# Three of a block's attention pairs run one stage earlier, and the last block's gathers are spread over more of its stage

## The chip, the cores and the metric

One core of one Trainium2 chip. The time is the device time of one execution of the kernel in microseconds (us), the median over several runs; lower is better. Before the change it is 3028.99 us (three runs, 3028.3 to 3031.79).

## What is computed

Eight sequences ("blocks") of 512 tokens with 64 features pass through one tower of three layers. The first embeds tokens and mixes neighbours by a masked distance matrix, then a small network; the second is causal attention with one head. The third, where nearly all the work lies, looks keys and values up in a big table (product keys) and then attends over them, for 8 heads:

```
q = (x @ Wq).reshape(b, n, HEADS, DIM) * DIM ** (-0.5)
kv_scores, indices = _pk(x, Wq_pk, pk_keys)      # 16 best of 64 x 64 keys, per token and head
ind = indices + offsets[None, None, :, None]
k = jnp.einsum('bnhk,bnhkd->bnhd', kv_scores, keys_table[ind])
v = jnp.einsum('bnhk,bnhkd->bnhd', kv_scores, values_table[ind])
sim = jnp.einsum('bihd,bjhd->bhij', q, k)        # causal, softmax, then @ v, and @ Wo at the end
```

Everything is float32; the tables have 4096 rows of 64 for each head, keys and values.

## The kernel before

The work of a block is cut into five kinds, each a generator that yields once per step on every engine (`front`, `top`, `back`, `dense`, `gather`).

- **front(b)**: the first two layers, and the similarities of the product keys.
- **top(b)**: for 4 tiles of 128 tokens the best 16 of each lane, their indices and weights. Most of its work is VectorE's (DVE).
- **dense(b)**: heads 0 to 3 don't gather. For each of 128 chunks of table rows PE spreads a small tile to all keys (two bf16 matmuls, L680 and L695), ScalarE (ACT) takes an exponential (L875), DVE masks it (L1192), and PE multiplies it with the table rows, two matmul records in float32 (L691). After every 32 chunks a head is complete: it goes through `kvT` and `dkv` to the DRAM tensor `kept` (L447).
- **gather**: heads 4 to 7. An item is one tile of 128 tokens of one head, 16 items a block (`ITEMS`). GpSimd (POOL) issues its 16 indirect DMAs (L485) into one of 3 slots (`SLOTS`), ACT scales the 16 rows (L899, beats 0 to 3 of `BEATS` = 6), DVE adds them (L1203, beat 4), and SyncE (SP) writes the sum to `kept` (L456, beat 5). POOL waits for the indices from `top`, and, before an item, until the item three earlier has been scaled. It has no place in the written order: it runs as early as these two waits let it.
- **back(b, part)**: attention over the looked-up keys and values, by pairs of heads (pairs 0 and 1 are the dense heads, 2 and 3 the gathered ones), one pair after another, each in 4 slots of 128 queries, 4 stages a slot. A part starts with a load of the pair (L406, from `kept`), then q (L610) and the transposed k (L495, tile kvp), then per slot scores (L502, L504), maximum (L1028), exponential (L730), reciprocal, scaling (L737), transposes (L495, tile prob), and the product with v (L653); a pair ends with its share of the output matmul (L639). The next pair's load stands at n % NT == 1 of the pair before, its k and q fetches at slots 2 and 3. `load_pair` waits on SP until the buffer's last user is done and until the pair's heads lie in `kept`.

`body_order(c)` writes the one order that all engines but POOL follow. It gives every step a place between 0 and 1 in body c and sorts. Body c holds the 128 dense steps of block c, front c + 2, top c + 1, back c - 1 and gather items: the last 8 of block c in its first half and the first 8 (`LEAD`) of block c + 1 in its second. `even(key, k, lo, hi, rank)` spreads k steps over lo to hi. In bodies 1 to 5 back c - 1 (4 pairs) lies in 0 to 0.52 and the front after it. The end differs:

```
if 0 <= c - 1 < NB - 1:
    line += even(("back", c - 1, 0), len(back_stages(c - 1, 0)), 0.0, BACK_TO if c < NB - 2 else 1.0 if c < NB - 1 else LAST_BACK_AT, 2)
if c == NB - 1:
    line += even(("back", c, 0), len(back_stages(c, 0)), LAST_BACK_AT, 1.0, 2)
if c == NB:
    line += even(("back", c - 1, 1), len(back_stages(c - 1, 1)), 0.1, 1.0, 2)
```

So body 6 has back 5 over its whole length; body 7 has back 6 (4 pairs) in 0 to 0.51, pairs 2, 3 and 0 of block 7 in 0.51 to 1.0, and its 8 items in 0 to 0.5; body 8, the tail, has the last 4 dense steps and pair 1 of block 7.

`Banks` hands the PSUM banks out in that same order, and every wait is on a semaphore counted from it.

Of the kernel before, what the change touches and what calls it, by code (L numbers as in the profile page):

```python
# [14 lines left out]
NB, T, D = 8, 512, 64  # L15
NT = T // P
# [13 lines left out]
ITEMS = NT * GH  # L30
# [5 lines left out]
AHEAD = 3  # L36
HOTS = 2
OUTS = 2
LEAD = 8
FRONT_AT = 0.52  # L40
BACK_TO = 0.52
TOP_TO = 0.97
LAST_BACK_AT = 0.51
BEATS = 6

TOP = ["max_a", "max_b", "at_a", "at_b", "logs", "drop_a", "drop_b", "next_a", "next_b", "nat_a", "nat_b", "cast", "cand", "candi",
# [17 lines left out]
FRONT_X |= {n for n in FRONT if n[:3] in ("qpk", "sim")}  # L64

PARTS = {(b, 0): [0, 1, 2, 3] for b in range(NB)}
PARTS[NB - 1, 0], PARTS[NB - 1, 1] = [2, 3, 0], [1]


def back_stages(b, part):  # L70
# [3 lines left out]
def attention_uses(key, j, slots, heads):  # L74

    n, r = divmod(j, SLOT_STAGES)
    if r == 0 and n < slots:
        for a in range(heads):
            yield key + ("S", n, a), ("S0", "S1")[a if heads == 2 else n % 2]
    if r == 0 and heads == 2 and n >= 2 and (n - 2) % NT == NT - 1:  # L80
        yield key + ("out", (n - 2) // NT), "X"
    if r == 0 and heads == 2 and n < slots - NT and n % NT >= 2:
        yield key + ("kq"[n % NT - 2], n // NT + 1), "X"
    if r in (1, 2) and r <= heads and 1 <= n <= slots:
        yield key + ("T", n - 1, r - 1), "X"
    if r == 3 and 1 <= n <= slots:
        yield key + ("av", n - 1), "X"
# [36 lines left out]
def body_order(c):  # L124

    line = []
    if 0 <= c < NB:
        line += even(("dense",), CHUNKS, 0.0, 1.0, 0)
    if c == NB:
        line += even(("dense",), 4, 0.0, 0.1, 0)  # L130
    if 0 <= c + 2 < NB:
        line += even(("front", c + 2), len(FRONT), FRONT_AT if c > 0 else 0.0, 1.0, 3)
    if 0 <= c + 1 < NB:
        line += even(("top", c + 1), NT * len(TOP), 0.0, TOP_TO, 4)
    if 0 <= c - 1 < NB - 1:
        line += even(("back", c - 1, 0), len(back_stages(c - 1, 0)), 0.0, BACK_TO if c < NB - 2 else 1.0 if c < NB - 1 else LAST_BACK_AT, 2)
    if c == NB - 1:
        line += even(("back", c, 0), len(back_stages(c, 0)), LAST_BACK_AT, 1.0, 2)
    if c == NB:
        line += even(("back", c - 1, 1), len(back_stages(c - 1, 1)), 0.1, 1.0, 2)  # L140
    if 0 <= c < NB:
        line += even(("gather",), BEATS * (ITEMS - LEAD), 0.0, 1.0 - LEAD / ITEMS, 1)
    if 0 <= c + 1 < NB:
        line += even(("gather",), BEATS * LEAD, 1.0 - LEAD / ITEMS, 1.0, 1)
    return [key for _, _, key in sorted(line, key=lambda e: e[:2])]


# [67 lines left out]
def tower(nc, d, out):  # L215
    ctx = ExitStack()
    with ctx:
# [116 lines left out]

        PAIR_AT = {}
        for b in range(NB):
            for part in range(2):
                for n, p in enumerate(PARTS.get((b, part), [])):
                    PAIR_AT[b, part, n] = (len(PAIR_AT), p)

# [16 lines left out]
        def _(sp):  # L357
# [51 lines left out]
            def back(b, part):  # L409
                load_pair(b, part, 0)  # L410
                for _ in range(4):
                    yield 0
                pairs = len(PARTS[b, part])
                for j in range(attention_stages(NT * pairs)):
                    n, r = divmod(j, SLOT_STAGES)
                    if r == 0 and n % NT == 1 and n // NT + 1 < pairs:
                        load_pair(b, part, n // NT + 1)
                    if j == attention_stages(NT * pairs) - 1 and (b, part + 1) not in PARTS:
                        sp.wait_ge(y_ready, b + 1)
                        sp.dma_start(out[b, :, :].rearrange("(t p) n -> p t n", p=P), y[:, :, :]).then_inc(y_out, 16)  # L420
                    yield 0
# [42 lines left out]
        @block.gpsimd  # L464
        def _(pool):
            def gather_embeddings(b):
                pool.wait_ge(ids_in, b * 16 + 16)
                if b:
                    at.wait_full(pool, "front", b - 1, "nbr")
                for t in range(NT):  # L470
                    pool.indirect_dma_start(emb[:, t, :], None, d["embed"], bass.IndirectOffsetOnAxis(ids[:, t:t + 1], 0)).then_inc(emb_in, 16)  # L471

            gather_embeddings(0)
            gather_embeddings(1)
            for G in range(NB * ITEMS):
                b, t, h = item(G)
                if G % ITEMS == LEAD + 2 and b + 2 < NB:
                    gather_embeddings(b + 2)
                if h % 2 == 0:
                    pool.wait_ge(idx_ready, (b * NT + t) * (GH // 2) + h // 2 + 1)  # L480
                if G >= SLOTS:
                    pool.wait_ge(scaled, G - SLOTS + 1)
                for s in range(TOPK):
                    k = h * TOPK + s
                    pool.indirect_dma_start(rows[:, G % SLOTS, s, :], None, d["table"],  # L485
                                            bass.IndirectOffsetOnAxis(idx[b % 2][:, t, k:k + 1], 0)).then_inc(rows_in[G % SLOTS], 16)

        @block.tensor
        def _(pe):
# [113 lines left out]
            def back(b, part):  # L603
# [19 lines left out]
                for j in range(attention_stages(N)):  # L623
                    n, r = divmod(j, SLOT_STAGES)
                    if r == 0 and n < N:
                        q, i = slot_pair(b, part, n)
                        if i == 0:
                            at.wait_free(pe, *key, "q", n // NT)
                            at.wait_free(pe, *key, "k", n // NT)
                        scores(key, n, i, 2, qP[q % 2], kP[q % 2])  # L630
                        if n < N - NT and i >= 2:
                            fetch("kq"[i - 2], n // NT + 1)
                    m = n - 2
                    if r == 0 and m >= 0 and m % NT == NT - 1:
                        q, p = PAIR_AT[b, part, m // NT]
                        at.wait_free(pe, *key, "av", m)
                        at.wait_room(pe, *key, "out", m // NT)
                        for t in range(NT):
                            last = mm(at.bank(*key, "out", m // NT)[:, t * D:(t + 1) * D], oT[q % 2][:, t * P:(t + 1) * P],  # L639
                                      w["wo"][:, p * D:(p + 1) * D], start=True, stop=True)  # L640
                        last.then_inc(at.full(*key, "out", m // NT), 1)
                    m = n - 1
                    if r in (1, 2) and 0 <= m < N:
                        pe.wait_ge(back_norm, (base + m) * 2 + r)
                        transposes((*key, "T", m, r - 1), [prob[:, m % 2, r - 1, k * P:(k + 1) * P] for k in range(m % NT + 1)], P)
                    if r == 3 and 0 <= m < N:
                        q, i = slot_pair(b, part, m)
                        at.wait_free(pe, *key, "T", m, 0)
                        at.wait_free(pe, *key, "T", m, 1)
                        at.wait_room(pe, *key, "av", m)  # L650
                        for k in range(i + 1):
                            for a in range(2):
                                last = mm(at.bank(*key, "av", m)[a * D:(a + 1) * D, 0:P], kvp[q % 2][:, k, 1, a, :],  # L653
                                          wide[:, m % 2 * 2 + a, k * P:(k + 1) * P], start=(k == 0), stop=(k == i))
                        last.then_inc(at.full(*key, "av", m), 1)
                    yield 0
# [56 lines left out]
        def _(act):  # L713
# [78 lines left out]
            def back(b, part):  # L792
# [17 lines left out]
                for j in range(attention_stages(N)):  # L810
                    n, r = divmod(j, SLOT_STAGES)
                    m = n - 1
                    if r == 0 and 0 <= m < N:
                        norms(m, m % NT, 2, back_inverse, base + m + 1, back_norm)
                    if r == 0 and n < N - NT and n % NT >= 2:
                        fetch("kq"[n % NT - 2], n // NT + 1)
                    if r == 2 and n < N:
                        exps(key, n, n % NT, 2, back_max, base + n + 1)
                    if r in (1, 2) and 0 <= m < N:
                        i = m % NT  # L820
                        copy((*key, "T", m, r - 1), wide[:, m % 2 * 2 + r - 1, 0:(i + 1) * P], at.bank(*key, "T", m, r - 1)[:, 0:(i + 1) * P])
                    if r == 3 and 0 <= m < N:
                        q, i = slot_pair(b, part, m)
                        copy((*key, "av", m), oT[q % 2][:, i * P:(i + 1) * P], at.bank(*key, "av", m)[:, 0:P])
                    yield 0
# [453 lines left out]
```

## Time and profile before

| | |
|---|---|
| median of three runs | 3028.99 us |
| the profiled execution | 3029.22 us |
| its span, from first to last instruction | 3027.4 us |
| mean granted clock of TensorE | 0.917 of full |
| busy: DVE, PE, POOL, ACT | 85, 78, 69, 65% |
| HBM read and written | 110 GB/s over the span |

The profile lists one execution. A busy time counts an engine's instructions, without waits, semaphores and DMA issues; on PE the records of neighbouring matmuls overlap, so the busy time of a stretch is less than the sum of its groups. "Idle before" is what an engine stood still ahead of a group and what ended it. A row of the view of windows has, in this order: start and end of a stretch (us from the start of the span), its length, the busy time and number of instructions of PE, PEld (weight loads), DVE, ACT and POOL, the granted clock of TensorE as a share of 2.4 GHz, the busy share of the DMA engines, and GB/s. Line numbers are those of the kernel before.

### The profile page before, as it was taken

What the parts mean: (1) busy time and instruction counts of PE and PEld (TensorE: products, weight loads), DVE (VectorE), ACT (ScalarE), POOL (GpSimd) and SP (SyncE); (2) the same over time, 40 slices, a digit from 0 to 9 for tenths busy, and PEclk for the clock granted to TensorE, in tenths of its full rate; (3) what the DMA queues carried; (4) which work ended last, traced back from release to release, by engine and by line L of the source; (5) the groups of instructions that cost most, each with busy time, mean ns of one, the idle gap of its engine ahead of it and who ended that gap; (6) DMA issues with size and microseconds to landing.
All of it is one profiled execution on the core that took longest, in us unless ns stands there. A gap on an engine that the chain in (4) does not pass through costs nothing.

```text
span 3027.4 us, 44387 instructions
## 1 busy us (share of the span) xinstructions
PE 2347.1 (78%) x10661; PEld 1189.0 (39%) x10848; DVE 2568.4 (85%) x9185; ACT 1979.6 (65%) x5169; POOL 2074.0 (69%) x2084
## 2 busy tenths in 40 slices
PE   4543667778878888788878888788878878778897
PEld 2322333334433444344433444344433434334443
DVE  2798689988999999989999899999999999974442
ACT  1234446657866787568866787568866777768764
POOL 1077777777777777777777777777777777777400
PEclk7655789999999999999999999899999999999997
DMA  2022344444444444445444444445444444444321
GB/s 69 28 63 60 95 122 119 112 124 123 120 132 113 127 128 116 122 117 137 118 133 113 127 129 115 121 117 137 119 115 113 131 124 122 119 123 126 105 88 35
DMA packets 440338, 337.49 MB, mean 111 GB/s; under 512 B 184401, under 2 KB 402193, under 8 KB 440081
## 3 DMA queue, kind: packets, MB, share of 16 engines
q1 hardware_dynamic: 372176, 197.46, 23.0%
q0 software_dynamic: 66560, 136.45, 18.0%
q8 instruction: 91, 1.49, 0.2%
q14 instruction: 167, 1.36, 0.1%
q10 hardware_dynamic: 1344, 0.72, 0.1%
HBM read 299.84 MB, written 34.60 MB: 110 GB/s over the span
## 4 chain that ended last, share of the span: by engine, by line
POOL 50%; issue 19%; PE 16%; DVE 12%; ACT 3%; DMA 1%; SPq 0%; DVEq 0%; POOLq 0%; ACTq 0%; another core or an unknown queue 0%
POOL rows L485 49%; PE acc L691 6%; DVE dprob L1192 2%; PE L L680 1%; PE X L495 1%; PE S L502 1%; PE L L695 1%; DVE kvo L1203 1%; PE X L653 1%; DVE hots L1160 1%; DVE besti L1060 1%; ACT turned L899 1%; DVE bestf L1172 1%; POOL emb L471 1%; ACT dprob L875 1%
## 5 line engine op out<-in xcount | busy, mean ns | idle before, releaser
L485 POOL DMA_INDIRECT rows<-in_table,idx x2048 | 2043.3, 998 | 731.1 <-issue 623.4
L691 PE MATMUL acc<-dprob,block_rows 128*128 128x512 f32 x2048 | 1091.6, 618 | 31.7 <-issue 13.6
L1192 DVE SCALAR_TENSOR_TENSOR dprob<-L,dprob 128x512 f32<-128x512 f32 x1024 | 697.5, 682 | 249.6 <-ACT dprob L875 131.9
L875 ACT ACTIVATE dprob<-L 128x512 f32<-128x512 f32 x1024 | 613.8, 600 | 311.7 <-PE L L680 256.9
L899 ACT ACTIVATE turned<-rows,wgt 128x128 f32<-128x128 f32 x2048 | 705.6, 496 | 91.8 <-DMA rows<-in_table,idx 83.7
L680 PE MATMUL L<-tile,spread 128*128 128x512 bf16 x896 | 353.8, 395 | 251.6 <-DVE dprob L1192 246.7
L691 PEld LDWEIGHTS acc<-dprob,block_rows 128*128 128x128 f32 x2048 | 401.0, 199 | 85.7 <-issue 38.0
L695 PE MATMUL L<-tile,spread 128*128 128x512 bf16 x965 | 378.4, 392 | 41.4 <-ACT dprob L875 31.8
L1203 DVE TENSOR_REDUCE kvo<-turned 128x128 f32<-128x2048 f32 x128 | 291.5, 2277 | 22.4 <-ACT turned L899 22.2
L680 PEld LDWEIGHTS L<-tile,spread 128*128 128x128 bf16 x1024 | 103.5, 101 | 518.0 <-DVE dprob L1192 288.5
L669 PE MATMUL X<-ident,hots 128*128 128x128 bf16 x2048 | 167.1, 241 | 124.2 <-DVE hots L1162 86.3
L718 ACT ACTIVATE wide<-X 128x512 f32<-128x512 f32 (+3 forms) x352 | 164.2, 470 | 115.8 <-PE X L495 84.9
L695 PEld LDWEIGHTS L<-tile,spread 128*128 128x128 bf16 x1024 | 102.8, 100 | 311.5 <-issue 230.6
L669 PEld LDWEIGHTS X<-ident,hots 128*128 128x128 bf16 x2048 | 151.5, 151 | 185.9 <-DVE hots L1162 147.8
L1060 DVE FIND_INDEX8 besti<-best,sim 128x8 uint32<-128x64 f32 x1024 | 201.6, 217 | 0.0
L730 ACT ACTIVATE prob<-S,negmax 128x128 f32<-128x128 f32 (+3 forms) x288 | 148.1, 523 | 24.4 <-DVE negmax L1028 13.7
L1160 DVE TENSOR_TENSOR hots<-key_at,best 128x2048 bf16<-128x2048 bf16 x128 | 155.6, 1215 | 6.8 <-PE X L669 6.5
L1162 DVE TENSOR_TENSOR hots<-hots,worth 128x2048 bf16<-128x2048 bf16 x128 | 156.8, 1225 | 4.4
L653 PE MATMUL X<-wide,kvp 128*64 128x128 f32 x1280 | 101.4, 288 | 67.9 <-issue 57.6
L737 ACT ACTIVATE prob<-prob,pinv 128x128 f32<-128x128 f32 (+3 forms) x288 | 146.6, 557 | 9.1 <-DVE pinv L1005 7.3
L495 PE MATMUL X<-ident,prob 128*128 128x128 f32 x720 | 127.9, 283 | 19.8 <-ACT prob L737 19.1
L502 PE MATMUL S<-kP,qP 64*128 64x128 f32 (+3 forms) x576 | 139.8, 510 | 3.5 <-issue 1.1
(143 smaller groups left out, 2907.3 us busy)
## 6 DMA issues: line engine op xcount, KB each, us to landing
block_rows<-in_dense SPq DMA_DIRECT2D x256, 256.0 KB
tile<-split SPq DMA_DIRECT2D x1024, 64.0 KB
rows<-in_table,idx POOLq DMA_INDIRECT x2048
kvp<-kept SPq DMA_DIRECT2D x32, 512.0 KB
split<-stage SPq DMA_DIRECT2D x32, 384.0 KB
rel<-in_rel SPq DMA_DIRECT2D x8, 1024.0 KB
kept<-kvo SPq DMA_DIRECT2D x128, 64.0 KB
kept<-dkv SPq DMA_DIRECT2D x64, 128.0 KB
```

Of the source, the lines that this page charges most:

```text
L485: pool.indirect_dma_start(rows[:, G % SLOTS, s, :], None, d["table"], bass.IndirectOffsetOnAxis(idx[b % 2][:, t, k:k + 1], 0)).then_inc(ro ...
L502: mm(at.bank(*key, "S", n, a)[:, 0:m], q[a * D:(a + 1) * D, i * P:m], k[a * D:(a + 1) * D, 0:m], start=True, stop=False)
L669: last = mm(at.bank(*key, "stair", hd)[:, 0:P], hots[hd % HOTS][:, :, a], ident16[:, :], start=(a == 0), stop=(a == TOPK - 1))
L680: mm(at.bank("L", n)[:, :], spread[:, n % 2, :], tile[:, u % TILES, :], start=True, stop=True).then_inc(at.full("L", n), 1)
L691: mm(acc[:, :], block_rows[:, k % RING, j, :], dprob[v % 3][:, :], start=(v % NCHUNK == 0), stop=(v % NCHUNK == NCHUNK - 1)).then_inc(bloc ...
L695: mm(at.bank("D", n)[:, :], spread[:, 2 + n % 2, :], tile[:, n // 2 % TILES, :], start=True, stop=True).then_inc(at.full("D", n), 1)
L875: fn(dprob[n % 3][:, :], at.bank("L", n)[:, :], ACT.Exp).then_inc(at.free("L", n), 1)
L899: last = fn(turned[:, G % TURNED, :, s], rows[:, G % SLOTS, s, :], ACT.Copy, scale=wgt[b % 2][:, t, h * TOPK + s:h * TOPK + s + 1])
L1060: m[r] = mark(V.max_index(inds(r)[:, lo:lo + 8], vals(r)[:, lo:lo + 8], src(r)))
L1160: done(V.tensor_tensor(hots4, key_at[:, :, :].unsqueeze(1).to_broadcast([P, 2, NK, TOPK]), best16[:, :, hd, :].unsqueeze(2).to_broadcast([ ...
L1192: V.scalar_tensor_tensor(mine[:, :], at.bank("D", v)[:, :], float(TOPK) + 0.5, mine[:, :], ALU.is_gt, ALU.mult).then_inc(at.free("D", v), 1)
L1203: V.tensor_reduce(kvo[:, G % OUTS, :], turned[:, G % TURNED, :, :], AX.X, ALU.add).then_inc(summed, 1)
```

## The change

The end of the order is now written as a table `BACKS`: for body c a list of (block, part, from, to). Three parts of a block are possible instead of two.

```
-LEAD = 8
+LEAD = [8] * NB
+LAST_TO = 0.7
-LAST_BACK_AT = 0.51
+BACKS = {c: [(c - 1, 0, 0.0, BACK_TO)] for c in range(1, NB - 1)}
+BACKS[NB - 2] += [(NB - 2, 0, 0.54, 1.0)]
+BACKS[NB - 1] = [(NB - 2, 1, 0.05, 0.25), (NB - 1, 0, 0.54, 0.72), (NB - 1, 1, 0.74, 1.0)]
+BACKS[NB] = [(NB - 1, 2, 0.1, 1.0)]
...
-PARTS[NB - 1, 0], PARTS[NB - 1, 1] = [2, 3, 0], [1]
+PARTS[NB - 2, 0], PARTS[NB - 2, 1] = [2, 3, 0], [1]
+PARTS[NB - 1, 0], PARTS[NB - 1, 1], PARTS[NB - 1, 2] = [0], [2, 3], [1]
...
+    for b, part, lo, hi in BACKS.get(c, []):
+        line += even(("back", b, part), len(back_stages(b, part)), lo, hi, 2)
+    here = ITEMS - LEAD[c] if 0 <= c < NB else 0
+    ahead = LEAD[c + 1] if 0 <= c + 1 < NB else 0
+    turn = 1.0 - ahead / ITEMS if c < 0 else here / (here + ahead) if c < NB - 1 else LAST_TO
+    line += even(("gather",), BEATS * here, 0.0, turn, 1)
+    line += even(("gather",), BEATS * ahead, turn, 1.0, 1)
```

What that gives, body by body:

| body | before | after |
|---|---|---|
| 1 to 5 | back c - 1 in 0 to 0.52 | the same |
| 6 | back 5 in 0 to 1.0 | back 5 in 0 to 0.52; block 6's pairs 2, 3, 0 in 0.54 to 1.0 |
| 7 | back 6 in 0 to 0.51; block 7's pairs 2, 3, 0 in 0.51 to 1.0; items in 0 to 0.5 | block 6's pair 1 in 0.05 to 0.25; block 7's pair 0 in 0.54 to 0.72, its pairs 2, 3 in 0.74 to 1.0; items in 0 to 0.7 |
| 8 | block 7's pair 1 in 0.1 to 1.0 | the same |

The place of the gather items is unchanged up to body 6. Two small edits hold in all bodies: a following pair's q is fetched in slot 2 and its k in slot 3 (before: k, then q), and its load is issued one slot later:

```
-                    if r == 0 and n % NT == 1 and n // NT + 1 < pairs:
+                    if r == 0 and n % NT == 2 and n // NT + 1 < pairs:
                         load_pair(b, part, n // NT + 1)
...
-                            fetch("kq"[i - 2], n // NT + 1)
+                            fetch("qk"[i - 2], n // NT + 1)
```

The loop that numbers the pairs runs over three parts instead of two, and POOL's `LEAD + 2` becomes `LEAD[b] + 2`, the same value.

## Rows read from the trace of the kernel before

**Rows 1.** The page, busy us of an engine, share of the span, instructions:
```profile
PE 2347.1 (78%) x10661; PEld 1189.0 (39%) x10848; DVE 2568.4 (85%) x9185; ACT 1979.6 (65%) x5169; POOL 2074.0 (69%) x2084
```
**Rows 2.** The page, the chain that ended last, shares by engine:
```profile
POOL 50%; issue 19%; PE 16%; DVE 12%; ACT 3%; DMA 1%; SPq 0%; DVEq 0%; POOLq 0%; ACTq 0%; another core or an unknown queue 0%
```
**Rows 3.** Windows: halves of bodies 5, 6 and 7, then the tail; columns as above:
```profile
2046.80:2217.00 170.20, 145.08 (x784) 76.14 (x797) 160.33 (x599) 138.49 (x381) 129.98 (x133) 0.99 0.46 124
2217.00:2388.20 171.20, 138.24 (x551) 67.18 (x561) 158.78 (x551) 107.86 (x268) 131.57 (x131) 0.95 0.43 115
2388.20:2544.00 155.80, 124.70 (x573) 60.32 (x582) 150.66 (x571) 113.97 (x303) 119.24 (x121) 0.98 0.47 127
2544.00:2699.40 155.40, 124.23 (x600) 61.83 (x610) 145.88 (x519) 111.09 (x294) 119.11 (x120) 0.97 0.46 122
2699.40:2864.80 165.40, 137.45 (x645) 68.36 (x656) 77.71 (x109) 125.53 (x354) 107.62 (x114) 0.95 0.43 117
2864.80:2983.10 118.30, 116.43 (x545) 58.81 (x554) 55.77 (x90) 76.91 (x187) 0.00 (x0) 1.00 0.29 84
2983.10:3027.40 44.30, 23.80 (x106) 14.00 (x104) 5.08 (x10) 15.32 (x43) 0.00 (x0) 0.58 0.08 21
```
**Rows 4.** Waits of POOL, 2046.8 to 2864: total us, times, longest us:
```profile
POOL rows L485 <- issue: 186.5, 612, 0.3
```
**Rows 5.** Groups by line on POOL, body 6, then 2699.4 to 2850:
```profile
L485 POOL DMA_INDIRECT rows<-in_table,idx x240 | 238.8, 995 | 73.1 <-issue 73.1
L485 POOL DMA_INDIRECT rows<-in_table,idx x114 | 107.6, 944 | 34.7 <-issue 34.7
```
**Rows 6.** Timelines of ACT (first, last) and POOL: start, us, instruction, idle before:
```profile
2706.90 1.38 ACT L899 ACTIVATE turned<-rows,wgt 128x128 f32<-128x128 f32 x4 [7.93 <-DMA rows<-in_table,idx]
2840.77 0.94 POOL L485 DMA_INDIRECT rows<-in_table,idx  x1 [0.30 <-issue]
2846.05 1.37 ACT L899 ACTIVATE turned<-rows,wgt 128x128 f32<-128x128 f32 x4
```
**Rows 7.** Groups by line in body 7, 2699.4 to 2983.1:
```profile
L691 PE MATMUL acc<-dprob,block_rows 128*128 128x512 f32 x255 | 132.7, 605 | 3.1 <-issue 1.9 <-DVE dprob L1192 0.9
L695 PE MATMUL L<-tile,spread 128*128 128x512 bf16 x120 | 46.0, 383 | 6.7 <-ACT dprob L875 6.7
L680 PE MATMUL L<-tile,spread 128*128 128x512 bf16 x112 | 43.3, 386 | 1.8 <-DVE dprob L1192 1.7
L495 PE MATMUL X<-ident,prob 128*128 128x128 f32 x140 | 24.3, 274 | 0.4
L502 PE MATMUL S<-kP,qP 64*128 64x128 f32 (+3 forms) x112 | 23.4, 495 | 0.3
L1028 DVE TENSOR_REDUCE negmax<-S 128x2 f32<-128x256 f32 (+3 forms) x28 | 23.0, 822 | 8.9 <-PE S L504 8.8
L653 PE MATMUL X<-wide,kvp 128*64 128x128 f32 x280 | 22.2, 288 | 17.5 <-issue 17.4
L504 PE MATMUL S<-causal,ident 128*128 128x128 bf16 x56 | 8.0, 224 | 0.0
L610 PE MATMUL X<-lnR,wq 64*128 64x512 f32 x14 | 7.9, 641 | 0.0
L639 PE MATMUL X<-wo,oT 128*128 128x64 f32 x56 | 7.3, 273 | 0.0
L495 PE MATMUL X<-ident,kvp 128*128 128x128 f32 x28 | 4.7, 295 | 0.0
```
**Rows 8.** The tile kvp, 2860 to 2900: duration ns min/median/max, first and last start:
```profile
L495 PE MATMUL X<-ident,kvp x8: 272/273/278, 2871.9 to 2888.8; 128*128 128x128 f32 x8
L406 SPq DMA_DIRECT2D kvp<-kept x2: 578/580/583, 2864.5 to 2876.2; - x2
```
**Rows 9.** The tail: a group by line, and a row of DVE's timeline:
```profile
L495 PE MATMUL X<-ident,kvp 128*128 128x128 f32 x4 | 1.1, 435 | 7.1 <-DMA kvp<-kept 7.1
...
2997.54 0.42 DVE L1028 TENSOR_REDUCE negmax<-S 128x2 f32<-128x256 f32 x1 [13.74 <-PE S L504]
```

More of the change, by code:

```diff
@@ L82, in attention_uses @@
     if r == 0 and heads == 2 and n < slots - NT and n % NT >= 2:
-        yield key + ("kq"[n % NT - 2], n // NT + 1), "X"
+        yield key + ("qk"[n % NT - 2], n // NT + 1), "X"
     if r in (1, 2) and r <= heads and 1 <= n <= slots:
@@ L134, in body_order @@
         line += even(("top", c + 1), NT * len(TOP), 0.0, TOP_TO, 4)
[L135 to L144, printed above, removed]
+    for b, part, lo, hi in BACKS.get(c, []):
[5 more added lines that the diff above has]
+    line += even(("gather",), BEATS * ahead, turn, 1.0, 1)
     return [key for _, _, key in sorted(line, key=lambda e: e[:2])]
@@ L336, in tower @@
         for b in range(NB):
-            for part in range(2):
+            for part in range(3):
                 for n, p in enumerate(PARTS.get((b, part), [])):
@@ L476, in _ @@
                 b, t, h = item(G)
-                if G % ITEMS == LEAD + 2 and b + 2 < NB:
+                if G % ITEMS == LEAD[b] + 2 and b + 2 < NB:
                     gather_embeddings(b + 2)
@@ L815, in back @@
                     if r == 0 and n < N - NT and n % NT >= 2:
-                        fetch("kq"[n % NT - 2], n // NT + 1)
+                        fetch("qk"[n % NT - 2], n // NT + 1)
                     if r == 2 and n < N:
```

## The prediction

> **What bounds the kernel now.** I read the page's busy table first: VectorE (DVE) is the busiest engine there, with 85% of the span [rows 1]. The chain that ended last says otherwise about rank: half of it is POOL, and "issue", most of which is POOL's too, is another 19% [rows 2]. So busy share alone doesn't name the bound, and I cut the time into stages. A body is the stretch in which the dense work of one block (128 steps, one DVE dprob each, L1192) runs; its ends are the start times of every 128th of these. The table of half bodies shows four regimes [rows 3]:
> - Body 5, the pattern of the middle bodies, takes 170.2 + 171.2 = 341.4 us. DVE is busy 94% of its first half.
> - Body 6, with only two pairs of attention in each half and no front, takes 155.8 + 155.4 = 311.2 us, DVE 97 and 94% busy. It is faster because it holds less.
> - Body 7 takes 165.4 + 118.3 = 283.7 us. Its first half has 8 gathers and 4 pairs; DVE is busy 47%, PE 83%. Its second half has 64 dense steps and 3 pairs and PE is busy 98.4%: PE sets the time there.
> - The tail, one pair alone, takes 44.3 us at a granted clock of 0.58.
>
> In all this POOL never waited for anyone: from 2046.8 on, its only idle is its own issue time [rows 4]. An item (16 gathers) takes it (238.8 + 73.1)/240 x 16 = 20.8 us in body 6 and (107.6 + 34.7)/114 x 16 = 20.0 us in body 7 [rows 5]. ACT, which scales the rows, had waited 7.9 us for them before item 120 (the first of body 7), and began the last item, 127, at 2846.05, about 4 us after POOL's last gather had ended [rows 6, 5]. From 2706.9 to 2846.05 is 139.1 us for 7 items, 19.9 each: POOL's pace. So the first half of body 7 is set by the gathers, and the second, from which they are gone, by PE. That is an unbalanced end: PE has spare time while rows arrive and none afterwards.
>
> **What the change moves.** Nothing is computed more or less often. (a) Body 6: back 5 is pressed into its first half, and three pairs of block 6 (2, 3, 0) come into its second. (b) Body 7 loses these three pairs; one of block 6 and three of block 7 are left. (c) Its 8 items are spread over 0 to 0.7 of it, not over 0 to 0.5. (d) q is fetched before k, and a pair's load stands one slot (4 stages) later. Two more parts start in body 7, each with an exposed load if it comes late. Bodies up to 5 keep their order but for (d).
>
> **Body 6, first half.** It now holds what body 5's first half holds: 4 pairs, half of a top, 8 items, 64 steps, no front. I take 170.2 us [rows 3]. Check by DVE: a pair costs it 23.0/7 = 3.3 us of maxima, nearly all of its share [rows 7], so 150.66 + 2 x 3.3 = 157.3, against 160.33 found in body 5. The time rose by more than that: 170.2 - 155.8 = 14.4 us for two pairs, 7.2 each, as queues that run in order wait for each other.
> **Body 6, second half.** 155.4 us now with two pairs; three then: 155.4 + 7.2 = 162.6. Below: if only DVE's time counts, 158.7. Above: 171.2, what body 5's second half takes with a front. Body 6 so takes 332.8 us (DVE-only 311.2 + 3 x 3.3 = 321.1; above 341.4), 21.6 more, and ends at 2388.2 + 332.8 = 2721.0 instead of 2699.4. POOL doesn't feel it: body 5 runs at a slower pace than this and POOL waits nowhere in it [rows 4]. It keeps its times and ends at about 2842 as before.
>
> **Body 7.** First the prices on PE. The rows of body 7 [rows 7] add up to 222.0 us for the dense matmuls (L691, L695, L680) and 97.8 for 7 pairs (L495 twice, L502, L653, L504, L610, L639); their union is 137.45 + 116.43 = 253.9 [rows 3], since records overlap. Scaled by 253.9/319.8 = 0.79 a pair costs PE 11.1 us, or 11.3 at the second half's 98.4%. Then that half gives (118.3 - 3 x 11.3)/64 = 1.32 us a dense step. (Some L680 records are missing; that moves the split, hardly the sum.) Three pairs less save 33.8 us at once. The new order gives the rest, because rows and PE work overlap longer.
>
> Item 127 begins at 7/8 x 0.7 = 0.6125 of the body, step 78.4, with 1.4 pairs behind it (all of block 6's pair 1, 0.4 of block 7's pair 0). At PE's full rate that is 78.4 x 1.32 + 1.4 x 11.3 = 119.3 us: 2840.3, before the rows are there. So two limits nearly meet: rows allow 2846.05, and PE with 10% lost in coupling gives 2852. I take 2850. Behind it: 49.6 steps x 1.32 + 2.6 pairs x 11.3 = 94.9 us, against the 137.1 that passed between 2846.05 and 2983.1 before. I add 3% (two pairs with 42 stages now stand in 33 steps, where 58 stages stood in 63) and 2 us for the loads of the new parts: 2850 + 97.8 + 2 = 2949.8. Body 7 takes 228.8 us. Below 214.2 (everything at PE's rate, 128 x 1.32 + 4 x 11.3); above 249.9 (283.7 - 33.8, all of today's idle stays).
>
> **Loads and (d).** Before, the load of block 7's first part was issued at 2864.5 and PE used the tile at 2871.9 without a wait [rows 8]; SP has 3 dense steps of lead in its order. The new starts leave 2.4 to 3 steps between load and use, 3 to 5 us, so a wait of 0 to 2 us each. (d) takes a wait off SP, behind which tile loads queue, but PE waits for no tile; in five bodies I cost it at 0, bounds -3 and +3 us (none of the waits of PE or ACT names it).
>
> **Tail.** The same pair, load and order: 44.3 us.
>
> **Sum.** 2388.2 + 332.8 + 228.8 + 44.3 = 2994.1 us of span. The profiled execution took 3029.22 beside a span of 3027.4, 1.8 more, and lies 0.2 above the median of the runs: 2994.1 + 1.8 = 2996 us, 33 faster.
>
> **A rule on the clock.** In the tail PE waited 7.1 us for the pair's load [rows 9] and the stretch ran at a mean granted clock of 0.58, part of it at 1.2 instead of 2.4 GHz; in the half body before, without such waits, it was 1.00 [rows 3]. The Trainium skill (TensorE: Matmul & The Clock Gate, "What's actually happening") says the same of the cause: throttled is the default, and activity releases it. It speaks against this change, which thins PE's work out between 0.25 and 0.54 of body 7 and adds starts of parts. By that rule a start that waits as in the tail would also run slower afterwards, rival B below; that PE kept 0.95 in the gather-paced half, with 28 us idle in small pieces [rows 3], is why I don't put it in the sum.
>
> **Rivals.**
> A, the floor: PE is ready and rows alone set item 127. 2846.05 + 94.9 + 44.3 = 2985.3, or 2987 us. For it: 119.3 us of work fit before the rows. Against: PE ran 83% in the gather-paced half.
> B, exposed loads: each of the three part starts in body 7 waits as the tail's, 3 x 7.1 = 21 us: 3017. For it: load and use are 3 steps apart. Against: [rows 8].
> C, the gain mostly eaten: body 6 becomes as long as body 5 (341.4) and body 7 keeps its idle (249.9): 2388.2 + 341.4 + 249.9 + 44.3 = 3023.8, or 3026 us.
> D, slower: in body 6 DVE has no spare time, and if the queues' fixed order exposes a pair's whole latency, as in the tail, where it is 3027.4 - 2997.5 = 29.9 us from the first maximum to the end [rows 9], three pairs cost 90 us instead of 21.6: 2994.1 + 68 = 3062, or 3064 us. It turns into a loss once a pair costs over 18 us there (55 us saved in body 7, by 3). Against: the same load costs 7.2 a pair in body 5.
>
> **Chances.** Forecast (2988 to 3008) 0.58, A 0.14, B 0.10, C 0.10, D 0.04, anything else 0.04. The range 2984 to 3017 holds the first three. A difference under 0.2% (6 us) can't be told from none. A, B and the forecast are faster; C is half faster, half the same: faster 0.90, same 0.05, slower 0.05.
>
> **What would show it.** Body 6's halves near 170 and 163 us; POOL without a wait and its last gather still ending near 2842; ACT's item 127 within 8 us of that; PE over 95% busy in body 7's last 0.3; L495 kvp without DMA waits outside the tail. Wrong, if POOL's end moves by over 5 us, if body 6 takes over 342, or if bodies 1 to 5 change.

## The result

3013.89 us, median of five runs (3008.98 to 3015.26), against 3028.7 before (five runs, 3028.3 to 3031.79). The ratio is 0.9944, 95% interval 0.9933 to 0.9955: 14.8 us faster, where 33 were forecast. The time lies inside the range (2984 to 3017), near its slow end, and 6 us outside the forecast's own bracket (2988 to 3008). The profiled execution is one of the two quickest: 3008.98 us, span 3007.1.

The view of windows of the kernel after, cut close to the dense steps of [rows 3] (halves of body 5, halves of body 6), then body 7 in three pieces (to 2822.3, its 57th dense step; to ACT's start of item 127 at 2860.8; the rest), then the tail. Columns as before: stretch, length, busy us (x instructions) of PE, PEld, DVE, ACT, POOL, granted clock, DMA share, GB/s.

```profile
2053.20:2223.40 170.20, 145.93 (x795) 76.13 (x794) 159.40 (x593) 137.78 (x379) 130.28 (x132) 0.99 0.45 123
2223.40:2395.00 171.60, 138.44 (x564) 66.84 (x563) 159.26 (x557) 108.52 (x270) 131.98 (x131) 0.96 0.42 115
2395.00:2564.20 169.20, 144.93 (x791) 75.40 (x790) 158.39 (x587) 137.06 (x378) 129.58 (x131) 0.99 0.45 123
2564.20:2724.90 160.70, 135.11 (x698) 67.86 (x698) 149.73 (x529) 124.48 (x336) 122.61 (x126) 0.99 0.47 128
2724.90:2822.30 97.40, 88.72 (x335) 39.94 (x335) 53.64 (x71) 71.46 (x189) 73.62 (x79) 1.00 0.52 145
2822.30:2860.80 38.50, 32.52 (x115) 14.04 (x114) 19.90 (x28) 25.55 (x70) 18.75 (x20) 1.00 0.48 136
2860.80:2963.50 102.70, 97.37 (x471) 49.59 (x470) 47.06 (x73) 68.74 (x170) 0.00 (x0) 0.98 0.23 69
2963.50:3007.10 43.60, 23.09 (x106) 13.45 (x104) 5.08 (x10) 15.32 (x43) 0.00 (x0) 0.61 0.08 22
```

The sum against the prediction's, on the span:

| | forecast | measured | off by |
|---|---|---|---|
| body 6 begins | 2388.2 | 2395.0 | +6.8 |
| body 6 | 332.8 | 329.9 | -2.9 |
| body 7 | 228.8 | 238.6 | +9.8 |
| tail | 44.3 | 43.6 | -0.7 |
| span | 2994.1 | 3007.1 | +13.0 |

So two terms carry the miss: time lost before anything was moved, and body 7. The median lies another 4.9 us above the profiled execution.

The chain that ended last has changed its kind. POOL, half of it in [rows 2], is down to 15%; PE and DVE lead. The page's part 4 of the kernel after:

```profile
PE 32%; DVE 31%; POOL 15%; issue 13%; ACT 8%; DMA 1%; SPq 0%; DVEq 0%; ACTq 0%; POOLq 0%
```

In body 7 ACT doesn't wait for rows any more. The last item's rows are issued by about 2847 and ACT comes to them 14 us later, where it came after 4 us in [rows 6]. Timelines of the kernel after, POOL then ACT:

```profile
2845.89 0.94 POOL L487 DMA_INDIRECT rows<-in_table,idx  x1 [0.30 <-issue]
...
2860.85 1.37 ACT L901 ACTIVATE turned<-rows,wgt 128x128 f32<-128x128 f32 x4
```

And two of the three parts that begin in body 7, block 6's pair 1 and block 7's pair 0, make PE wait for their load, which happened nowhere outside the tail before. The waits of PE in body 7 of the kernel after (who waited for what: us, times, longest):

```profile
PE X L497 <- DMA kvp<-kept: 5.2, 2, 2.8
```

The chain that ended last has both loads, and ahead of the second the write of the same pair to `kept`, which block 7's dense heads had only just completed (start, us, what):

```profile
2735.58 6.25 DMA kvp<-kept
...
2839.52 2.39 DMA kept<-dkv
2841.98 6.21 DMA kvp<-kept
```

A load takes 6.2 us from its start to its landing here, and 3.8 in the tail. PE asked for the first after 3.9 us and for the second after 3.4.

### The profile page after: what moved, and what is told of

Read it like the earlier page. It is cut to its first block, busy times and chain, and to the rows that moved or that the text cites. A ratio compares the mean times of both kernels' runs of the same rounds, so it can differ in the third digit from the quotient of the medians.

```text
span 3007.1 us, 44574 instructions
## 1 busy us (share of the span) xinstructions
PE 2362.3 (79%) x10848; PEld 1189.6 (40%) x10848; DVE 2566.4 (85%) x9185; ACT 1979.2 (66%) x5169; POOL 2078.5 (69%) x2084
## 4 chain that ended last, share of the span: by engine, by line
PE 32%; DVE 31%; POOL 15%; issue 13%; ACT 8%; DMA 1%; SPq 0%; DVEq 0%; ACTq 0%; POOLq 0%
POOL rows L487 14%; PE acc L693 11%; DVE dprob L1194 6%; DVE kvo L1205 4%; PE L L682 4%; PE L L697 3%; DVE hots L1162 2%; ACT turned L901 2%; PE S L504 2%; PE X L497 2%; DVE besti L1062 2%; ACT dprob L877 2%; PE X L655 2%; DVE bestf L1174 2%; PE X L671 2%
## 5 line engine op out<-in xcount | busy, mean ns | idle before, releaser
L1194 DVE SCALAR_TENSOR_TENSOR dprob<-L,dprob 128x512 f32<-128x512 f32 x1024 | 697.9, 683 | 241.4 <-ACT dprob L877 138.0
L682 PE MATMUL L<-tile,spread 128*128 128x512 bf16 x1024 | 402.6, 393 | 252.5 <-DVE dprob L1194 237.7
L697 PE MATMUL L<-tile,spread 128*128 128x512 bf16 x1024 | 400.6, 391 | 25.7 <-ACT dprob L877 25.5
L682 PEld LDWEIGHTS L<-tile,spread 128*128 128x128 bf16 x1024 | 103.1, 101 | 493.0 <-DVE dprob L1194 265.3
L497 PE MATMUL X<-ident,prob 128*128 128x128 f32 x720 | 126.7, 282 | 22.2 <-ACT prob L739 19.8
```

The lines of the kernel that those rows point to most:

```text
L682: mm(at.bank("L", n)[:, :], spread[:, n % 2, :], tile[:, u % TILES, :], start=True, stop=True).then_inc(at.full("L", n), 1)
L697: mm(at.bank("D", n)[:, :], spread[:, 2 + n % 2, :], tile[:, n // 2 % TILES, :], start=True, stop=True).then_inc(at.full("D", n), 1)
L1194: V.scalar_tensor_tensor(mine[:, :], at.bank("D", v)[:, :], float(TOPK) + 0.5, mine[:, :], ALU.is_gt, ALU.mult).then_inc(at.free("D", v), 1)
```

## The experiments

Times are medians; each ratio is against runs of the kernel before on the same chip beside it (three groups, with medians of 3029.6, 3031.4 and 3031.9 us, single runs from 3025 to 3036). Where ends of bodies are given, they come from the profiled execution of each.

### Which edit costs the middle bodies?

**Moves only.** The kernel after, less the two small edits:

```
-                    if r == 0 and n % NT == 2 and n // NT + 1 < pairs:
+                    if r == 0 and n % NT == 1 and n // NT + 1 < pairs:
...
-        yield key + ("qk"[n % NT - 2], n // NT + 1), "X"
+        yield key + ("kq"[n % NT - 2], n // NT + 1), "X"
```
(and the same in the fetches of PE and ACT)

> The changed kernel with the two small edits undone (k fetched before q, a following pair's load at slot 1). Theory 1: the 6.8 us by which body 6 begins later than before (2395.0 instead of 2388.2) come from these edits, so body 6 begins at 2388 +- 1 again and the time falls by about 7 us, to 3002 to 3007. Theory 2: the shift is only how one execution differs from the next, or comes with another code layout: body 6 begins at 2392 to 2396 and the time stays at 3009 to 3015. Bodies 6 and 7 last 330 and 238 us by either.

3001.95 us (2999.75 to 3003.69, four runs), ratio 0.9905 (0.9889 to 0.9920). This interval and that of the kernel after (0.9933 to 0.9955) don't meet. Body 6 begins at 2389.4. Theory 1 holds, with more than its 7 us: the small edits take back 12 us of the gain.

**Small edits only**, in the kernel before:

> The kernel before with only the two small edits. Theory 1 (they cost time in the middle bodies): body 6 begins at 2395 +- 2 and the time is 3034 to 3036. Theory 2 (they cost nothing): 3027 to 3030, body 6 begins at 2388.

3032.45 us, ratio 1.0006 (0.9997 to 1.0015). In its profile body 6 begins at 2397.6, 9.4 us late, as theory 1 says; in the time 3 us are left, which the interval can't tell from none, and which lies between the two expectations. The half that held is the trace's. Part of the loss is given back at the end: bodies 6 and 7 together take 591.1 us there instead of 594.9 (its last step is at 2988.7, against 2983.1). The old body 7 waits for rows, and ACT's waits for them fall from 14.5 to 10.8 us, as POOL's last gather came only about 6 us later. The moves take that cushion away, which fits that the edit costs little alone and 12 us beside them; of the 9 us between 3 and 12 this explains about 4, and the rest stays open.

**Order only.** Moves only, plus q before k; the load stays at slot 1:

> The kernel with the moves only, plus q fetched before k (slots 2 and 3); a following pair's load stays at slot 1. If the order of the two fetches costs the time of bodies 1 to 5 (q's and k's bank, PE work and ACT copy change places in the fixed order), body 6 begins at 2394 to 2397 and the time is 3009 to 3013. If it is the later load, body 6 begins at 2389 and the time is 3000 to 3004.

3013.13 us, ratio 0.9948 (0.9934 to 0.9961), body 6 begins at 2398.4. The order of the two fetches is the whole cost; the later load costs nothing that shows. The start of the first and of the last of 129 dense DVE steps gives body 6's ends. The view of L1194 in body 6, moves only:

```profile
L1194 DVE SCALAR_TENSOR_TENSOR dprob<-L,dprob x129: 661/682/693, 2389.4 to 2717.5; 128x512 f32<-128x512 f32 x129
```
and order only:
```profile
L1194 DVE SCALAR_TENSOR_TENSOR dprob<-L,dprob x129: 661/681/693, 2398.4 to 2726.9; 128x512 f32<-128x512 f32 x129
```
Both bodies last 328 us; the 9 us are older. 2.6 of them are there when body 1 begins, before any of these fetches, so they are only how two executions differ; 3.7 come in bodies 3 to 5. There DVE is busy 956.4 and 956.5 us, so all of the 3.7 is idle time of DVE: before the dense step it rises by 4.8 us, in both of its kinds, and elsewhere it falls a little. ACT waits longer for q, but by almost as much less for k (7.6 us before, 3.4 now); what grows is its wait ahead of the dense exponential, from 91.3 to 98.4 us. Moves only (1364.8 to 2389.4, 1024.6 us):
```profile
DVE dprob L1194 <- ACT dprob L877: 27.2, 43, 1.2
DVE dprob L1194 <- PE L L697: 15.1, 23, 1.5
...
ACT qP L720 <- PE X L612: 8.0, 9, 1.7
```
Order only (1370.1 to 2398.4, 1028.3 us):
```profile
DVE dprob L1194 <- ACT dprob L877: 29.6, 41, 1.8
DVE dprob L1194 <- PE L L697: 17.5, 24, 1.5
...
ACT qP L720 <- PE X L612: 13.1, 9, 1.7
```

**q in slot 1.** Is it the k that now comes late, or the q that comes early? Moves only, with q fetched in slot 1 and k in slot 2 as before:

```
-        yield key + ("kq"[n % NT - 2], n // NT + 1), "X"     # slots 2, 3
+        yield key + ("qk"[n % NT - 1], n // NT + 1), "X"     # slots 1, 2
```

> The kernel with the moves only, with q of a following pair fetched in slot 1 instead of slot 3; k stays in slot 2. Theory K (the late k costs: k in slot 3 stands beside the longest scores and close before the next pair's first): body 6 begins at 2386 to 2390 and the time is 2999 to 3003. Theory Q (the order of the middle bodies suffers when q leaves slot 3): body 6 begins at 2394 or later, 3008 to 3013.

3013.68 us, ratio 0.9933 (0.9921 to 0.9946), body 6 begins at 2395.5. Theory K gave 2999 to 3003, and k is where it was: moving q alone costs as much. But part of it is lost in another place. Body 6 lasts 335.8 us here against 328.5 in order only, the difference being mostly in its first half (174.3 and 169.4 us), so one cause for both orders isn't shown. They share two things: q has left slot 3, and q is fetched before k. No run parts these, as k in slot 1 and q in slot 2 would. The traces say that DVE's and ACT's waits grow, not by which step first.

The traces of all thirteen kernels bear the loss out. The steps L1192 (L1194 and so on in the other kernels) give the time from the start of body 1, the first with these fetches, to the start of body 6:

| fetches of a following pair | kernels | bodies 1 to 5 | body 6 begins |
|---|---|---|---|
| k in slot 2, q in slot 3 | before, moves only, and the four below that keep this order | 1713.5 to 1718.9 us | 2388.2 to 2392.3 |
| q in slot 2, k in slot 3 | after, small edits only, order only, and the two of the next part | 1717.3 to 1722.7 | 2394.8 to 2398.4 |
| q in slot 1, k in slot 2 | this one, and late k with q in slot 1 | 1720.5 and 1731.8 | 2395.5 and 2406.5 |

The medians of the first two groups, 1714.5 and 1722.1, are 7.6 us apart.

### Is it the moved pairs or the spread items?

**Spread, no move.** Block 6's pairs stay in body 7, items to 0.7:

```
-BACKS[NB - 2] += [(NB - 2, 0, 0.54, 1.0)]
-BACKS[NB - 1] = [(NB - 2, 1, 0.05, 0.25), ...
+BACKS[NB - 2] = [(NB - 3, 0, 0.0, 1.0)]
+BACKS[NB - 1] = [(NB - 2, 0, 0.0, 0.51), ...
-PARTS[NB - 2, 0], PARTS[NB - 2, 1] = [2, 3, 0], [1]
```

> The changed kernel without the move: block 6's four pairs stay in body 7 (0 to 0.51) and body 6 holds only back 5, over its whole length; the items still go to 0.7 and block 7's pairs are still split. Theory A (moving pairs gives little, the overlap of rows and PE work gives most): body 6 takes 311 us, body 7 248 us at PE's full rate plus 15 to 22 for what gathers and part starts cost, so 263 to 270; sum 2395 + 311 + 266 + 44 = 3016, a time of 3015 to 3022. Theory B (the three pairs taken out of body 7 are the gain): body 7 stays at 280 or more and the time is over 3028.

3030.57 us, ratio 0.9997 (0.9988 to 1.0006): no gain at all. Body 6 took 314.8 us and body 7 276.9, above the 263 to 270 of theory A. Its time fits B's, though B had 280 or more for body 7: both theories missed a half. This kernel and the next also hold the small edits, so the kernel to set them against is small edits only, at 3032.45.

**Move, no spread.** `LAST_TO = 0.5`:

> The changed kernel with the items of body 7 in 0 to 0.5 as before. Theory A: rows set item 127 again, now at 2851 (POOL is 5 us later since the middle bodies) and at place 0.4375 of the body; behind it 72 steps x 1.32 + 3 pairs x 11.3 = 129 us, so body 7 ends at 2980 to 2983 and the time is 3026 to 3030: the move alone gives nothing. ACT waits for rows 20 us or more. Theory B: the move alone saves 34 - 19 = 15 us, 3014 to 3018.

3035.58 us, ratio 1.0016 (1.0006 to 1.0025): slower than before, 3 us above small edits only, and 6 us above theory A's range, far from B's. ACT waits for rows again. Waits of ACT in this kernel, 2726 to 2860, and the row of its timeline in which item 127 begins:

```profile
ACT turned L901 <- DMA rows<-in_table,idx: 19.7, 3, 8.4
...
2849.64 1.09 ACT L901 ACTIVATE turned<-rows,wgt 128x128 f32<-128x128 f32 x3 [7.21 <-DMA rows<-in_table,idx]
```

Body 6 has grown by 19 us and body 7 shrunk only by 21 (262.3 instead of 283.7), as the half with the gathers can't be shorter than the rows allow. So beside the small edits neither edit is worth anything by itself (spread 2 us faster than small edits only, move 3 slower, with overlapping intervals both), and together they gain 15 us on the kernel before. With the old order of the fetches both gain 28; each alone wasn't run in that order. The move empties the first half of body 7, the spread puts dense work where the pairs stood.

### What does body 7 still lose?

The rest is tried on the kernel with the moves only, whose body 7 takes 237.6 us:

```profile
2717.50:2955.10 237.60, 217.06 (x900) 103.32 (x916) 120.52 (x172) 165.38 (x426) 94.10 (x100) 0.99 0.39 112
```

**Late k.** Three empty stages between the load and q, k in the parts that begin at 0.05 and 0.54:

```
+PAD = {(NB - 2, 1): 3, (NB - 1, 0): 3}
-    return ["load", "soon", "q0", "k0"] + ...
+    return ["load", "soon"] + ["pad"] * PAD.get((b, part), 0) + ["q0", "k0"] + ...
```

> The kernel with the moves only, and three empty stages between the load and the first q and k of the two parts that begin body 7's first and second half. Theory L (the loads are exposed): PE's two waits for kvp in body 7 (2.1 to 2.5 us each, 4.6 in all) go, body 7 falls from 237.6 to 233 +- 1 and the time by 3 to 5 us. Theory H (the loss of that stretch lies elsewhere, the waits are only where it shows): the waits go and body 7 stays within 1.5 us.

2998.93 us (2992.91 to 3000.31), ratio 0.9890 (0.9875 to 0.9905). Both waits for kvp are gone and body 7 is 3.0 us shorter:

```profile
2719.60:2954.20 234.60, 219.06 (x917) 103.21 (x916) 120.41 (x172) 164.85 (x426) 92.31 (x98) 0.99 0.40 113
```

The wait goes as both theories have it, and body 7 lies nearer theory L's 233 +- 1. The times agree (3 us), but the two intervals overlap, and equal stages differ by as much from one execution to the next: body 6, which this edit doesn't touch, took 331.1 us here and 328.1 with the moves only. So the waits are shown gone, the gain isn't shown. Part of the 4.6 us came back as a wait for table rows of the dense work, 4.0 us where it was 0.9; PE's waits in body 7 with late k:

```profile
PE acc L696 <- DMA block_rows<-in_dense: 4.0, 3, 2.0
```

**Half the scaling.**

```
-                            for s in range(4 * k, 4 * k + 4):
+                            for s in range(4 * k, 4 * k + (2 if G >= NB * ITEMS - 8 else 4)):
```

> The kernel with the moves only, but ACT scales only 8 of the 16 rows of each of the last 8 items (half of that scaling is left out; all gathers, sums and writes stay). ACT has 22 us less to do in 0 to 0.7 of body 7. If the 14% that this stretch takes over PE's rate come from ACT's bursts of four scalings ahead of the dense exponentials, item 127 begins 6 to 10 us earlier (2844 to 2848; rows allow 2846) and the time falls by 6 to 9 us. If they come from loads and from PE's own order, it falls by less than 3 us.

3000.41 us, ratio 0.9904 (0.9889 to 0.9919). Body 7 takes 233.0 us, 4.6 less; the time moved by 1.5, which is nothing within its interval. ACT begins item 127 at 2850.5 instead of 2853.9, where the first theory had 2844 to 2848. The time fits the second theory; if ACT's bursts cost something, it is at most these 3 to 5 us, not 6 to 10.

**Items to 0.6**, with late k (`LAST_TO = 0.6`):

> The kernel with moves only and late k (three empty stages after the two loads), with the items of body 7 in 0 to 0.6 instead of 0 to 0.7. If PE's work and the rows nearly meet at 0.7, then at 0.6 rows set the time again: the last item begins at place 0.525, which PE reaches at about 2831, while its rows are there at 2846; ACT waits for rows 10 to 15 us, body 7 takes 247 to 250 instead of 234.6 and the time is 3010 to 3015. If the end of the items' stretch is of no account, the time stays at 2997 to 3001.

3007.29 us, ratio 0.9920 (0.9908 to 0.9932), with body 7 at 237.8 instead of 234.6. Slower, as the first theory has it, but its reason shows little: no wait of ACT is put down to rows, where 10 to 15 us were expected. ACT begins item 127 at 2841.4, after 1.0 us for which the profile names no cause, and POOL's last gather ends at 2839.6; PE's stretch before it took 121 us where I had 111. The two limits meet there just so. Of the 8 us in the medians the end of the order accounts for 3, and in the profiled execution body 6 already began 3.8 us later than with late k, which an edit of body 7's order can't cause. Where the rest comes from stays open.

### The price of a pair

**Two pairs moved** (2 and 3), block 6's pairs 0 and 1 in 0.05 to 0.42 of body 7:

```
-BACKS[NB - 1] = [(NB - 2, 1, 0.05, 0.25), ...
+BACKS[NB - 1] = [(NB - 2, 1, 0.05, 0.42), ...
-PARTS[NB - 2, 0], PARTS[NB - 2, 1] = [2, 3, 0], [1]
+PARTS[NB - 2, 0], PARTS[NB - 2, 1] = [2, 3], [0, 1]
```

> The kernel with the moves only, but two pairs (2, 3) move into body 6 instead of three, and block 6's pairs 0 and 1 lie in 0.05 to 0.42 of body 7. By the prices of the prediction body 6 falls by 5 to 7 us (to 321 to 323) and body 7 grows by 11 to 13 (to 249 to 251): the time is 3006 to 3010. If the third pair only fills waits in body 7 (its price there is below 6 us), the time stays at 3000 to 3003.

3012.75 us, ratio 0.9938 (0.9925 to 0.9952): 11 us slower than with three. Body 6 falls by 1.0 us only (328.1 to 327.1), while body 7 grows by 14.4:

```profile
2716.30:2968.30 252.00, 231.35 (x1015) 111.66 (x1014) 124.54 (x180) 177.34 (x464) 92.52 (x98) 0.99 0.38 107
```

A pair's price on PE has to be read between traces with the same records. This one has 1015 in body 7; moves only has 900, where late k shows 917 for the same matmuls. Against late k (219.06 us, x917) a pair is 98 records more and 12.3 us, against the 11.1 of my sum. In body 6 the third pair fills waits: PE's wait for DVE ahead of L682 is 32.6 us with two pairs and 24.1 with three, ACT's for PE ahead of the dense exponential 35.4 and 16.3.

**Late k and q in slot 1** together:

> Both: late k in the parts that begin in body 7, and q in slot 1. By theory K 2996 to 3000 us, the sum of the two; by theory Q 3006 to 3010.

3013.78 us, ratio 0.9933 (0.9918 to 0.9949). That is above theory K's 2996 to 3000 and 4 us above Q's range too. Body 7 took 231.0 us. Body 6 began at 2406.5, but the profiled execution is the slowest of six that lie far apart (3007.09 to 3019.53).

The lowest median is that of moves only with late k: 2998.93 us, 1.1% below the kernel before, 15 us below the change. From moves only (3001.95) its interval doesn't part it.

## Why the prediction was off

**Held.** Body 6's halves: 169.2 and 160.7 us, forecast 170.2 and 162.6, read from what the same mix took in [rows 3]. For the second half the sum is luckier than its reason: it was 155.4 and 7.2 for a third pair, but with two pairs that half already takes 158.3 in the two-pair run, and the third adds about 1. POOL stayed clear of everything but ACT's scaling, 1.5 us in all. PE was busy 97% of the last 70 us of body 7 (67.88 us). The tail: 43.6 for 44.3.

**Failed: the small edits at 0, bounds -3 and +3.** They cost 6.8 us by the start of body 6 and 12 by the medians. The reasoning was that no wait of PE or ACT in the trace named the fetches, and that is no ground: in a body where DVE is busy 94% and every queue keeps one written order, moving 1 us of PE work can shift many small waits. The bound should have come from the spread between bodies of the same order: bodies 2 to 5 of the kernel before vary between 338.4 and 341.4 us. Over five bodies that is up to 15 us, not 3.

**Mis-sized: PE's loss in the stretch with gathers.** I allowed 8% over PE's own rate up to item 127 and took 2850 - 2721.0 = 129.0 us; it took 135.9, 14% over 119.3. Of the 14.7 us in which PE stood idle there (the two rows: 135.9 less 88.72 and 32.52), 5.2 are the loads of the two parts, for which I had 2: I had right that 3 to 5 us pass between load and use, but never set them against what a load takes, 6.2 us. The sign that would have told me: in [rows 3] PE is busy 83% beside gathers. I put all of that down to the rows. A small slip is in the same term: `even` puts step j of k at (j + 0.5)/k, so item 127 stands at 0.620 and not at 0.6125 of the body, 0.9 dense steps or 1.2 us later. And "rows allow 2846.05" was no limit that [rows 6] shows, as ACT has no idle time before that row; where ACT did wait for item 127's rows, in move without spread, it began 2.6 us after POOL's last gather (2847.05 to 2849.64).

**Mis-sized: the price of a pair and of its surroundings.** 11.1 us on PE; 12.3 by the two-pair run. Some of the difference is in the missing records of [rows 7], which I had said move the sum hardly at all. Behind item 127 body 7 took 102.7 us and not 99.8.

**Wrong in its reasons: "three pairs less save 33.8 us at once, the new order gives the rest".** Moved without the spread, the pairs save 21 us in body 7, and body 6 loses 19. Rival A priced a floor only for the kernel with both edits; I didn't ask what each would be worth without the other.

**The rivals.** A (rows alone set item 127) isn't what happened: ACT was 14 us late for its rows. B had the place right and the size wrong: two starts of three waited, 2.4 and 2.8 us, not 7.1 each. That the time (3014) comes so near B's 3017 is luck: B's 21 us weren't lost where it had them, and the range holds the time only because B had widened it. The clock stayed at full in the two pieces with these waits (1.00 and 1.00). It fell once in body 7, in the third piece (0.98; 0.81 from 2876 to 2885), after PE had stood idle for 2.4 us at 2874.8, and 0.61 was granted in the tail. In the first part of body 7 the change raised the clock, from 0.95 [rows 3] to 1.00, where I had the rule speak against it. The Trainium skill (TensorE: Matmul & The Clock Gate, "What's actually happening") has activity release the throttle; the trace agrees, as PE was busy 83% of the first half of body 7 before and 91 and 84% of the two pieces in its place, and 53% of the tail. C's halves didn't come (body 6 330 and not 341, body 7 239 and not 250), though more than half of the forecast gain was eaten, by an edit that C had no part in. D is refuted: body 6 grew by 18.7 us, not 90, and the third pair there costs 1 us.

**What would show it wrong** named an end of POOL over 5 us later: it was 2846.8, 5.1 us late. It named bodies 1 to 5 changing: they took 1719.8 us where they had taken 1714.7. Both fit the cost of the small edits. Two of the signs that it is right didn't come either: ACT's item 127 was 14 us behind POOL's end and not within 8, and L495 (now L497) did wait for kvp outside the tail.

## What to carry to other kernels

Where a stage with slow arrivals is followed by one that is bound by an engine, moving work out of the stage and spreading the arrivals over it belong together; each alone gave nothing here (ratios 1.0016 and 0.9997), both gave 0.9944, all three with the small edits in; without these, both gave 0.9905. A third pair in a stage whose engine is busy 94% cost 1 us, filling waits of PE and ACT, and took 14 from the stage it left. And an edit that only swaps two cheap steps in a written order isn't free: price it by how much equal stages differ, and test it apart from the edit it comes with. Where a part is loaded, count the time between load and use against what a load takes (6.2 us here, 3.4 to 3.9 given).

## What was not expected

The swap of two fetches of about 1 us each cost 12 us (3001.95 to 3013.13 to 3013.89), in stages where neither was on a path that the profile names. Moving q to a third place cost the same (3013.68). Single executions of one kernel also differ more than I allowed: the kernel before ran from 3025.0 to 3036.2 us in 27 runs of one group.
